# Expert routing phase: the routing mask reread from DRAM and masked on GpSimd, evictions and rectifications redistributed

**Profile.** One profiled execution on the slowest core, in us unless ns is written; L12 is line 12 of the kernel. 1 busy time (PEld: TensorE's weight loads), 2 busy tenths in 40 slices (PEclk: granted clock), 3 DMA queues, 4 the chain that ended last, 5 costly groups with the idle time before them and its releaser, 6 DMA issues.

```text
span 2650.0 us, 45971 instructions; the slowest of 8 cores (2635.3 to 2650.0 us)
## 1 busy us (share of the span) xinstructions
PE 2171.2 (82%) x15602; PEld 1036.5 (39%) x15840; DVE 1258.8 (48%) x2211; ACT 792.4 (30%) x1490; POOL 486.9 (18%) x757
## 2 busy tenths in 40 slices
PE   2588889898898846699999999999992388777776
PEld 1234434344443423244444444444441266223222
DVE  2357787877776652233333333333321255444444
ACT  1344444444444401101111020202010266333333
POOL 4122333323332331000000000000001133111111
PEclk9789999999999987899999999999996699898989
DMA  9602121212111139810101001010105833011111
GB/s 113 86 13 41 37 45 37 45 33 48 35 35 32 35 77 146 127 40 12 37 25 33 24 25 40 9 40 9 33 15 125 170 49 55 33 40 45 44 41 56
DMA packets 81056, 131.39 MB, mean 50 GB/s; under 512 B 8224, under 2 KB 30880, under 8 KB 80832
## 3 DMA queue, kind: packets, MB, share of 16 engines
q0 software_dynamic: 48736, 61.12, 16.6%
q1 hardware_dynamic: 32096, 67.32, 7.5%
HBM read 147.46 MB, written 41.94 MB: 71 GB/s over the span
## 4 chain that ended last, share of the span: by engine, by line
PE 71%; DVE 9%; issue 8%; DMA 5%; ACT 3%; SPq 1%; POOL 1%; another core or an unknown queue 1%; DVEq 1%; ACTq 0%; POOLq 0%
PE PK L461 12%; PE PK L491 12%; PE PK L467 11%; PE PK L224 8%; PE PK L242 5%; PE PK L570 4%; PE PK L232 4%; PE PK L584 3%; PE PK L533 3%; DMA XP<-x 2%; DMA YR<-y1d 2%; DVE BF L676 2%; PE PK L517 2%; DVE F L926 1%; SPq L1406 1%
## 5 line engine op out<-in xcount | busy, mean ns | idle before, releaser
L1108 ACT ACTIVATE SL<-PK 128x512 bf16<-128x512 f32 (+1 forms) x176 | 105.0, 597 | 781.4 <-PE PK L461 781.4
L461 PE MATMUL PK<-H,W 128*128 128x512 bf16 (+1 forms) x1376 | 330.4, 380 | 5.7 <-DVE H L821 2.1
L467 PE MATMUL PK<-H,W 128*128 128x512 bf16 (+1 forms) x1377 | 330.4, 380 | 1.6
L862 DVE TENSOR_TENSOR UB<-SL,PK 128x512 bf16<-128x512 bf16 (+1 forms) x176 | 121.0, 687 | 437.5 <-PE PK L467 437.5
L491 PE MATMUL PK<-W,UB 128*128 128x512 bf16 x1376 | 306.5, 381 | 23.0 <-DMA W<-w 21.2
L491 PEld LDWEIGHTS PK<-W,UB 128*128 128x128 bf16 x1408 | 137.2, 98 | 188.3 <-issue 27.0
L467 PEld LDWEIGHTS PK<-H,W 128*128 128x128 bf16 (+1 forms) x1408 | 138.4, 98 | 166.8 <-issue 1.6
L461 PEld LDWEIGHTS PK<-H,W 128*128 128x128 bf16 (+1 forms) x1408 | 134.4, 98 | 160.7 <-issue 12.4
L1242 POOL TENSOR_TENSOR QT<-QR,EQ 128x512 bf16<-128x512 bf16 x64 | 73.7, 1151 | 572.0 <-ACT EQ L1045 572.0
L1142 ACT CAST IB<-PK 128x512 bf16<-128x512 f32 x192 | 104.2, 589 | 219.5 <-PE PK L570 219.5
L533 PE MATMUL PK<-PB,YR 128*128 128x128 bf16 x1024 | 86.5, 233 | 95.1 <-DMA YR<-y1d 78.7
(11 more groups left out here) (134 smaller groups left out, 3030.9 us busy)
## 6 DMA issues: line engine op xcount, KB each, us to landing
F<-f POOLq DMA_DIRECT2D x8, 2048.0 KB, 38.3
y<-OU SPq DMA_DIRECT2D x32, 512.0 KB, 2.6
W<-w POOLq DMA_DIRECT2D x10, 1024.0 KB, 54.4
XP<-x POOLq DMA_DIRECT2D x32, 256.0 KB, 4.7
permtm<-x POOLq DMA_DIRECT2D x32, 256.0 KB, 4.6
x2d<-permreg SPq DMA_DIRECT2D x32, 256.0 KB, 2.0
xsd<-permreg SPq DMA_DIRECT2D x32, 256.0 KB, 2.2
X2L<-x2d SPq DMA_DIRECT2D x32, 256.0 KB, 4.0
```

The costliest lines, as they stand in the source:

```text
L461: i = e.matmul(PK[2 * (mc % 2)][0:rows, :], W1[:, kc, mc * 128:mc * 128 + rows], H2[t % 2][:, kc, :], start=(kc == 0), stop=(kc == NKC - 1))
L467: i = e.matmul(PK[2 * (mc % 2) + 1][0:rows, :], W2[:, kc, mc * 128:mc * 128 + rows], H2[t % 2][:, kc, :], start=(kc == 0), stop=(kc == NKC ...
L862: e.tensor_tensor(UB[0:rows, mc, :], SL[k % 2][0:rows, :], PK[2 * (mc % 2) + 1][0:rows, :], ALU.mult).then_inc(S["v_u"], 1)
L1108: e.activation(SL[k % 2][0:rows, :], PK[2 * (mc % 2)][0:rows, :], AF.Silu).then_inc(S["s_silu"], 1)
```

**Timings so far.**

| what | value |
|---|---|
| median of 3 runs | 2650.8 us |
| the profiled execution | 2651.9 us, span of its slowest core 2650.0 us |
| spans of the 8 cores | 2635.3 to 2650.0 us |
| busy in the span: PE / DVE / ACT / POOL | 82% / 48% / 30% / 18% |
| chain that ended last | PE 71%, DVE 9%, issue 8%, DMA 5%, ACT 3% |
| `expand` (L549): TensorE busy, idle before it | 28.9 us, 60.7 us (58.6 of it for VectorE's L926) |
| first part of phase C | about 2095 to 2250 us, TensorE busy 82 to 84% |
| the 16 pairs | about 2255 to 2650 us, TensorE busy about 75% |
| a `crs` on GpSimd | three operations of 221, 567 and 265 ns |
| an `onorm` on ScalarE (L1147) | 1245 ns |
| an output store of 512 KB | lands 2.6 us after issue |

**Computes.**

```python
grouped = x.reshape(x.shape[:-2] + (-1, ne, d))
logits = jnp.einsum('...btd,des->...btes', grouped, controller) + tie
perm = (logits == jnp.max(logits, axis=-3, keepdims=True)).astype(x.dtype)
sel = jnp.einsum('...btd,...btes->...besd', grouped, perm)
inner = jax.nn.relu(jnp.einsum('...besd,esdf->...besf', sel, f1) + bias)
inter = jnp.einsum('...besf,esfd->...besd', inner, f2)
out = jnp.einsum('...besd,...btes->...btd', inter, perm)
x = _layernorm(x + out)
```

**Patch.** The 0/1 matrix that repeated the mask rows (`rexp`) goes away with `expand` and `pxev`. In phase B the mask is also written to a DRAM scratch `pmd`, tile by tile. In phase C SyncE's queue reads it back repeated over 16 partitions, 8 transfers for each pair, and GpSimd multiplies the whole 128x2048 matrix of the pair by the group mask in place (`pxmask`), ahead of that pair's `crs`. A load is issued once the scatter of two pairs earlier is over and the stores ahead of it in the queue are issued. Of the 16 half-block copies of a pair ScalarE now makes 10 and VectorE 6. The first scatter waits for blocks 0 to 4 at its start and for blocks 5, 6 and 7 at the matmul that reads each. `onorm` of the pair's second tile moves behind all of ScalarE's copies, and VectorE's copies stand between single half tiles of `outz`. The rectifications are split evenly over ScalarE and VectorE, put one by one between the copies of the iteration two later, and their PSUM results use four banks in place of two.

```diff
@@ -54,12 +54,13 @@
     for nm, shp in [("ident", [128, 128]), ("bdm", [128, 128]), ("maskc", [128, 128]),
-                    ("bdP", [128, 8]), ("rexp", [64, 8 * 128]), ("maskg", [128, 256])]:
+                    ("bdP", [128, 8]), ("maskg", [128, 256])]:
         dC[nm] = nc.dram_tensor("c_" + nm, shp, BF16, kind="ExternalInput").ap()
...
     xsd = nc.dram_tensor("xsd", [TOK, D], BF16, kind="Internal").ap()
+    pmd = nc.dram_tensor("pmd", [NES, TOK], BF16, kind="Internal").ap()
     y1d = nc.dram_tensor("y1d", [TOK, D], BF16, kind="Internal").ap()
@@ -165,6 +165,9 @@
 
+    ACN = (0, 1, 3, 4, 5, 6, 8, 9, 10)
+    DVN = (0, 1, 1, 2, 3, 4, 4, 5, 6)
+
     PK = [top.enter_context(nc.psum_tensor("PK%d" % i, [128, 512], F32)) for i in range(8)]
@@ -511,10 +514,11 @@
                 if it >= 2:
-                    e.wait_ge(S["s_inn"], (it - 1) * 8)
+                    e.wait_ge(S["s_inn"], (it - 1) * 4)
+                    e.wait_ge(S["v_inn"], (it - 1) * 4)
             for kc in range(NKC):
                 for par in range(2):
-                    i = e.matmul(PK[4 + it % 2][hs(par), pr * 64:(pr + 1) * 64],
+                    i = e.matmul(PK[4 + 2 * (it % 2) + pr % 2][hs(par), pr * 64:(pr + 1) * 64],
                                  F1[blk % 2][:, kc, (2 * pr + par) * 64:(2 * pr + par + 1) * 64],
@@ -540,17 +544,6 @@
 
-        def expand(p):
-            for bb in range(4):
-                k = p * 4 + bb
-                if k > 0:
-                    e.wait_ge(S["v_px"], k)
-                for b2 in range(2):
-                    i = e.matmul(PK[4][:, b2 * 256:(b2 + 1) * 256],
-                                 RX[:, (2 * bb + b2) * 128:(2 * bb + b2 + 1) * 128],
-                                 PFM[:, p * 256:(p + 1) * 256], start=True, stop=True)
-                i.then_inc(S["p_px"], 1)
-
         def f2blk(p, b):
@@ -558,8 +551,8 @@
             if k >= 2:
-                e.wait_ge(S["s_ib"], (k - 1) + (k - 1) // 2)
-                e.wait_ge(S["v_ib"], (k - 1) - (k - 1) // 2)
+                e.wait_ge(S["s_ib"], 10 * ((k - 1) // 8) + ACN[(k - 1) % 8])
+                e.wait_ge(S["v_ib"], 6 * ((k - 1) // 8) + DVN[(k - 1) % 8])
             elif p == 0 and b == 0:
@@ -575,20 +568,21 @@
             if a == 0 and half == 0:
-                e.wait_ge(S["s_ib"], 12 * (p + 1))
-                e.wait_ge(S["v_ib"], 4 * (p + 1))
-                e.wait_ge(S["v_px"], 4 * (p + 1))
+                e.wait_ge(S["g_px"], p + 1)
             if z >= 2:
...
             for b in range(8):
+                if a == 0 and half == 0 and b in (0, 5, 6, 7):
+                    n = 5 if b == 0 else b + 1
+                    e.wait_ge(S["s_ib"], 10 * p + ACN[n])
+                    e.wait_ge(S["v_ib"], 6 * p + DVN[n])
                 i = e.matmul(PK[6 + half][:, :], PX[p % 2][:, b, a * 128:(a + 1) * 128],
...
 
-        e.wait_ge(S["s_inn"], 128)
-        e.wait_ge(S["d_rx"], 32)
-        expand(0)
+        e.wait_ge(S["s_inn"], 64)
+        e.wait_ge(S["v_inn"], 64)
         for b in range(8):
@@ -597,7 +591,6 @@
             if p + 1 < NPR:
-                expand(p + 1)
                 for b in range(4, 8):
@@ -907,6 +900,13 @@
         join_B(e)
+
+        def relu(it, pr):
+            pi = (it // 4) * 8 + pr
+            e.wait_ge(S["p_f1"], it * 8 + 8)
+            e.tensor_scalar(IN[:, pi, (it % 4) * 64:(it % 4 + 1) * 64], PK[4 + 2 * (it % 2) + pr % 2][:, pr * 64:(pr + 1) * 64],
+                            FBC[:, pi:pi + 1], 0.0, ALU.add, ALU.max).then_inc(S["v_inn"], 1)
+
         for it in range(16):
@@ -916,16 +916,11 @@
                               ).then_inc(S["v_sel"], 1)
-
-        def pxev(p):
-            for bb in range(4):
-                k = p * 4 + bb
-                e.wait_ge(S["p_px"], k + 1)
-                if p >= 2 and bb == 0:
-                    e.wait_ge(S["p_sct"], 4 * (p - 1))
-                e.tensor_tensor(PX[p % 2][:, 2 * bb:2 * bb + 2, :], PK[4][:, :].rearrange("p (b t) -> p b t", t=256),
-                                MG.rearrange("p t -> p () t").broadcast_to([128, 2, 256]),
-                                ALU.mult).then_inc(S["v_px"], 1)
+                if it >= 2 and a % 2:
+                    relu(it - 2, a)
+        for it in (14, 15):
+            for pr in range(1, 8, 2):
+                relu(it, pr)
 
@@ -934,41 +929,41 @@
 
-        def outz(p, a):
-            tt = 2 * p + a
-            for half in range(2):
-                z = tt * 2 + half
-                e.wait_ge(S["p_sct"], z + 1)
-                if half == 0 and tt >= 2:
-                    e.wait_ge(S["d_ou%d" % (tt % 2)], 16 * (tt // 2))
-                e.tensor_tensor(OU[tt % 2][:, half * 512:(half + 1) * 512], PK[6 + half][:, :],
-                                YR[:, tt, half * 512:(half + 1) * 512], ALU.add).then_inc(S["v_oz"], 1)
-                e.wait_ge(S["v_oz"], z + 1)
+        def outz(p, q):
+            tt, half = 2 * p + q // 2, q % 2
+            z = tt * 2 + half
+            e.wait_ge(S["p_sct"], z + 1)
+            if half == 0 and tt >= 2:
+                e.wait_ge(S["d_ou%d" % (tt % 2)], 16 * (tt // 2))
+            e.tensor_tensor(OU[tt % 2][:, half * 512:(half + 1) * 512], PK[6 + half][:, :],
+                            YR[:, tt, half * 512:(half + 1) * 512], ALU.add).then_inc(S["v_oz"], 1)
+            e.wait_ge(S["v_oz"], z + 1)
+            if tt > 0:
+                e.wait_ge(S["v_cag"], tt)
+            e.bn_stats(BS2[:, half, :], OU[tt % 2][:, half * 512:(half + 1) * 512]).then_inc(S["v_cst"], 1)
+            if half == 1:
+                e.wait_ge(S["v_cst"], 2 * tt + 2)
                 if tt > 0:
-                    e.wait_ge(S["v_cag"], tt)
-                e.bn_stats(BS2[:, half, :], OU[tt % 2][:, half * 512:(half + 1) * 512]).then_inc(S["v_cst"], 1)
-            e.wait_ge(S["v_cst"], 2 * tt + 2)
-            if tt > 0:
-                e.wait_ge(S["g_crs"], tt)
-            e.bn_aggr(BA2[:, :], BS2[:, :, :]).then_inc(S["v_cag"], 1)
+                    e.wait_ge(S["g_crs"], tt)
+                e.bn_aggr(BA2[:, :], BS2[:, :, :]).then_inc(S["v_cag"], 1)
 
...
         e.wait_ge(S["s_sel"], 128)
-        e.wait_ge(S["d_rx"], 32)
-        pxev(0)
-        for b in range(0, 8, 2):
+        for b in (0, 2, 3, 4, 6, 7):
             ibev(0, b)
         for p in range(NPR):
-            if p + 1 < NPR:
+            more = p + 1 < NPR
+            outz(p, 0)
+            if more:
                 ibev(p + 1, 0)
-            outz(p, 0)
-            if p + 1 < NPR:
+            outz(p, 1)
+            outz(p, 2)
+            if more:
                 ibev(p + 1, 2)
-            outz(p, 1)
-            if p + 1 < NPR:
-                pxev(p + 1)
-                ibev(p + 1, 4)
-                ibev(p + 1, 6)
+            outz(p, 3)
+            if more:
+                for b in (3, 4, 6, 7):
+                    ibev(p + 1, b)
 
@@ -1113,7 +1108,7 @@
             pi = (it // 4) * 8 + pr
-            e.activation(IN[:, pi, (it % 4) * 64:(it % 4 + 1) * 64], PK[4 + it % 2][:, pr * 64:(pr + 1) * 64],
+            e.activation(IN[:, pi, (it % 4) * 64:(it % 4 + 1) * 64], PK[4 + 2 * (it % 2) + pr % 2][:, pr * 64:(pr + 1) * 64],
                          AF.Relu, bias=FBC[:, pi:pi + 1]).then_inc(S["s_inn"], 1)
@@ -1125,20 +1120,18 @@
                        ).then_inc(S["s_sel"], 1)
-            if it > 0:
-                for pr in range(8):
-                    relu(it - 1, pr)
-        for pr in range(8):
-            relu(15, pr)
+                if it >= 2 and a % 2 == 0:
+                    relu(it - 2, a)
+        for it in (14, 15):
+            for pr in range(0, 8, 2):
+                relu(it, pr)
 
...
                 e.wait_ge(S["p_sct"], 4 * ((k - IBR) // 8 + 1))
-            for half in range(2):
-                if half == 0 and b % 2 == 0:
-                    continue
+            for half in ((0, 1) if b in (1, 5) else (1,)):
                 e.copy(IB[k % IBR][:, half * 512:(half + 1) * 512], PK[2 * (b % 2) + half][:, :]
@@ -1155,15 +1148,11 @@
                 ibev(p + 1, 1)
-                onorm(2 * p)
-                for b in range(2, 6):
+            onorm(2 * p)
+            if p + 1 < NPR:
+                for b in range(2, 8):
                     ibev(p + 1, b)
-                onorm(2 * p + 1)
-                for b in range(6, 8):
-                    ibev(p + 1, b)
-            else:
-                onorm(2 * p)
-                onorm(2 * p + 1)
+            onorm(2 * p + 1)
 
@@ -1350,16 +1339,27 @@
 
+        def pxmask(p):
+            e.wait_ge(S["g_bd"], p + 1)
+            e.wait_ge(S["d_px%d" % (p % 2)], 16 * 8 * (p // 2 + 1))
+            if p == 0:
+                e.wait_ge(S["d_rx"], 16)
+            e.tensor_tensor(PX[p % 2], PX[p % 2], MG.rearrange("p t -> p () t").broadcast_to([128, 8, 256]),
+                            ALU.mult).then_inc(S["g_px"], 1)
+
         e.wait_ge(S["p_f1"], 128)
...
         e.wait_ge(S["g_ms"], 2)
```

(37 more changed lines are left out.)

**Forecast.** TensorE was taken to set the pace but wait, with load, mask, scale, normalization and block 2's copy as each pair's new limit. Pairs 43, start 4 and selection 12 us sum to 59 us saved: 2592 us, range 2552 to 2632.

**After the run.** The kernel needs nearly the same time, 0.5% more.

The changed kernel takes 2660.7 us (median of 19 runs, as 2650.8 us is of the 19 runs of the kernel before), 1.005 times the time before, with a 95% interval of 1.003 to 1.007. It is slower by 0.5%, and the forecast of 2592 us, range 2552 to 2632, missed it by 69 us.

What follows compares the result with a forecast made beforehand.

Steps and rivals of the forecast that it cites:

- 43 from the pairs: Pair stage: a pair falls from 24.73 us to 20.5 to 23, likeliest 21.8; 2.9 x 15, about 43 us.
- 4 from the start of the pairs: Start of the pair stage: copying can go on during the first mask, 4 us gained.
- eight issues of 0.42 us and a landing of some 2.5 us: Mask load of each pair: issued about 2 us into the pair behind the preceding store, ending near 8 us.
- The chain itself: Each pair: load ends near 8 us, mask 12.4, scale 14, normalization 15.2, then block 2's copy; blocks 4 to 7 near 16.
- The mask: GpSimd's masking of 2048 columns per pair: estimated 4.2 us from 399 ns for 128 columns and 1151 for 512.
- Blocks 4 to 7: End of each pair on TensorE: begin near 16 us, take 4.5 us at full clock or 7 at the lower.
- The selection term: Selection part: the 1.75 us rectification burst no longer holds up copies; 0.8 us for each of 16 iterations, 12 us.
- Fewer copies on ScalarE and an earlier first scatter: Each pair: ScalarE's twelve copies become ten and the first scatter starts before the last copy, perhaps 1.5 us more.
- The strongest way to slower: Pair stage: 1,024 short pieces or slower masking add 5 us; pair 26.5 us, kernel about 2665; slower given 0.07.

**Why the prediction was wrong.**

**The main cause.** The forecast was 59 us less: 43 from the pairs, 12 from the selection, 4 from the start of the pairs. The 16 pairs became 10 us longer instead (373.8 to 383.8 us). In the changed kernel the reload of the mask stands on the path that sets every pair but the first: store, load, GpSimd's mask, GpSimd's scale, ScalarE's normalization, ScalarE's copy of block 2, TensorE's blocks 4 to 7. The load took 9.7 us on average, and TensorE, which had lost 5.6 us a pair of mostly idle expansion, stood still for 9.5 us in the pair read instead. With the loads of all but the first two pairs left out (the masks then multiply old values) and everything else kept, the 16 pairs took 257.5 us in place of 383.8 and the kernel 2529.0 us in place of 2660.7. With the loads and masks kept and only GpSimd's two scales put ahead of its mask they took 296.0 us and the kernel 2567.1 us. It is the place of the load in the in-order chain that costs, not the traffic and not the mask; the lower clock that the pauses brought was about 1 us of the 9 that a pair lost to the load.

**The step that failed: "eight issues of 0.42 us and a landing of some 2.5 us", a load of 5.8 us.** The chain itself was forecast as it came out: store, load, mask, scale, normalization, the copy of block 2, and only then blocks 4 to 7. The size of one term was not. In the two pairs read the issues took 3.6 and 4.4 us (one of eight took 0.78 us or more), near the 3.4 forecast, and the last transfer landed 7.0 and 5.0 us after its issue, not 2.5. Over 14 pairs of one core the load took 9.7 us, 3.9 more than forecast, and the pair 26.0 us, 4.2 more than the likeliest 21.8. Fourteen times that is 59 us. The first pair, whose load had been issued ahead, took 16.6 us, 5 less than forecast. The pairs thus account for 53 of the 69 us of the miss, the selection below for 12 and the start for 1. I had taken the landing of a 512 KB store, 2.6 us, whose 128 pieces are 4 KB each, for a load that has 1024 pieces of 512 bytes. With the scratch laid out so that each piece is 4 KB, same bytes and same eight transfers, the load took 6.6 us, a pair that waited for it 22.8 us and the kernel 2615.0 us, inside the forecast range, though above its middle. That layout also put the pieces side by side in DRAM, so size and place are not told apart. The Trainium skill, "DMA: Bandwidth & Descriptors", under "Specifications", puts the smallest transfer for the full rate at 512 B. By that line these pieces are just large enough, and the trace does not agree for this load: 64 KB transfers of 512-byte pieces landed in a median of 4.5 us, those of 4 KB pieces in 2.8 us.

**Terms that held.** The mask was estimated at 4.2 us from two smaller GpSimd multiplications and measured 4.05. Blocks 4 to 7 were given 4.5 us at full clock or 7 at the lower one, and took 6.6 us at a granted clock of 0.55, after 9.5 us in which TensorE stood still. The start of the pairs was to gain 4 us and gained 2.7. In the pair read, one of the longest, block 4 began 20.9 us into the pair in place of the forecast 16, and those 5 us are the error of the load, 10.8 us there. (The forecast also says that before the change these blocks began 13.6 us into a pair; by its own rows it is 24.73 - 8.10 = 16.6. The figure enters no term of the sum.)

**The selection term: 12 us forecast, 0 measured.** The forecast held that a burst of eight rectifications (1.75 us) by ScalarE once in an iteration holds up its copies and so TensorE, and took 0.8 us of it for each of 16 iterations. The part took 152.9 us before and 153.0 us after, and 151.2 to 152.3 us in four other kernels with the same selection code. The waits bound what there was to gain, and I had not asked for them. On core 6, in a window of 135 us before the change, TensorE waited for ScalarE's rectifications and for its copies of the selected tokens (L1125) for

```profile
PE PK L517 <- ACT IN L1116: 3.1, 8, 0.5
...
PE PK L533 <- ACT SE L1125: 2.2, 5, 1.0
```

and in the same window of the changed kernel for VectorE's rectifications for

```profile
PE PK L521 <- DVE IN L907: 4.0, 9, 0.5
```

So at most some 5 us could be gained by these waits, and single rectifications between the copies took 4 us of them back. The total idleness of TensorE did not move either (columns: window, length, busy of PE first; before, then after):

```profile
2100.00:2241.00 141.00, 119.16 (x2853) 98.51 (x2852) 83.14 (x121) 91.59 (x233) 50.95 (x124) 0.95 0.33 61
```

```profile
2097.00:2240.00 143.00, 120.79 (x2851) 100.12 (x2849) 93.20 (x175) 81.89 (x175) 50.29 (x123) 0.93 0.33 60
```

It is 21.8 us of 141 and 22.2 us of 143. Busy time went from ScalarE (91.6 to 81.9 us) to VectorE (83.1 to 93.2 us), and the part did not get shorter or longer by it. Of TensorE's other pauses in the 135 us, 7.2 us before and 7.3 after were waits for GpSimd's block-diagonal matrices, which the change left alone, and 7 and 9 us carry no releaser in the trace. No run undid the spreading alone; that it gained next to nothing rests on these parts of the traces.

**What was right but hidden.** Fewer copies on ScalarE and an earlier first scatter were put at 1.5 us a pair. With the expansion restored and this part kept, a pair was 1.3 us shorter than before and the kernel took 2627.6 us. The mask path then gave back that gain and 10 us more: 30 us in 15 pairs.

**The strongest way to slower was the one that came.** It named a load and mask 5 us longer, 26.5 us a pair and 2665 us, at a chance of 0.07. The load was 3.9 us longer than forecast on average, the pairs that waited for it took 26.0 us, and the kernel 2660.7 us. The error was the confidence, given on a landing time of another kind of transfer, in a chain where every microsecond of that landing is paid 14 times.

**What to carry to other kernels.**

When work moves to an engine with little to do, list what stands behind it in that engine's program order: here a scale of 1 us behind a mask that waited for a load, and moving it ahead of the mask took 94 us off the changed kernel, with the same work. A transfer's time is to be taken from rows with pieces of the same size, not of the same bytes. A load that stands behind a store in its queue starts late whatever its data allow: here it was issued 18 us after its buffer was free (2394.35 to 2412.57). No run issued it ahead of that store with all else kept. "Issue the DMA early, do compute, wait on its semaphore late", says the Trainium skill ("DMA: Bandwidth & Descriptors", under "Rules for kernel authors"); the runs agree: with the scales put ahead of the mask the wait for the load came later in GpSimd's order, it fell from 233.9 to 5.2 us, and the kernel from 2660.7 to 2567.1 us.

**What the runs showed of the hardware.**

Eight transfers of 64 KB read from DRAM with repetition moved 512 KB. Cut into 1024 pieces of 512 bytes they took 8.3 to 10.8 us from first issue to use on one core, 9.7 on average, and cut into 128 pieces of 4 KB 6.6 us, with about the same time for the issues. In both cases the 512 KB store issued just ahead moved at the same time. During the slow load the DMA engines were not full (share 0.45, 99 GB/s; last two columns), and during the load of 4 KB pieces they moved more (0.57, 159 GB/s); changed kernel first:

```profile
2412.57:2423.41 10.84, 8.88 (x52) 3.21 (x48) 6.56 (x11) 1.66 (x3) 0.00 (x0) 1.00 0.45 99
```

```profile
2413.05:2419.65 6.60, 6.60 (x39) 2.45 (x36) 4.36 (x8) 1.66 (x3) 0.00 (x1) 1.00 0.57 159
```

What sets the time of a short piece stays open.

The granted clock fell where TensorE paused for long in every pair: from 2300 to 2500 us it was 0.83 in the changed kernel (TensorE busy for 138 of 200 us, a pause of 9.5 us in the pair read) and 1.00 with the loads left out (busy for 180, waits of 1.3 us at most). Busy time alone does not order the kernels: the one with the expansion put back had 0.86 at 162 us, the kernel before 0.90 at 150. The price was small beside that of the pause: after it blocks 4 to 7 took 6.6 us at 0.55, near the lower of the two levels (1.2 of 2.4 GHz), and 5.5 us at 1.00 with the loads left out.
